# Projection units on the bank of the turns, an earlier output projection, and casts on ScalarE in a two-batch transformer layer

### What is the reference?

```python
residual = x
xn = layernorm(x, ln1_w, ln1_b)
shift_a, scale_a = split(t_emb @ wt_attn + bt_attn)
xn = xn * (1 + scale_a) + shift_a
q, k, v = (heads(xn @ w + b) for w, b in ((wq, bq), (wk, bk), (wv, bv)))
attn = softmax(q @ k.T / sqrt(32))
x = residual + (attn @ v) @ wo + bo
residual = x
xn = layernorm(x, ln2_w, ln2_b)
shift_f, scale_f = split(t_emb @ wt_ffn + bt_ffn)
xn = xn * (1 + scale_f) + shift_f
h = gelu(xn @ w1 + b1)               # 512 -> 2048
x = residual + h @ w2 + b2
```

### What does the change do?

- Seven units (q of four groups, three `o` units) take bank TR between turns; the rest stay on G. The rule of who frees a bank is computed from one list of TR's uses.
- `v` unit (0, 2) goes from the opening to pass 0, `v` unit (1, 1) from pass 1 to pass 0. The `o` units stand in slots 18, 28, 34 and 37 of pass 1 instead of 29, 38, 41 and 44.
- Batch 0's second moments stand in slot 42 instead of 49, its rows in 45 instead of 51, the `f` turns in 51 to 54 instead of 53 to 57, and the first two `up` blocks in 56 to 63 instead of 58 to 63.
- The HI casts of turned rows of batch 1 and of the second norm, and of the first six feed-forward weight pieces, are done by ScalarE; VectorE keeps the subtractions, those of the weights a slot later.

```diff
--- before.py
+++ after.py
@@ -219,22 +219,22 @@
             return [SUB * t + s for s in range(SUB)]
         UNITS = [(-1, "k", 0, 0, whole_slot(9), 40), (-1, "q", 0, 0, whole_slot(10), 44), (-1, "v", 0, 0, [44, 44, 45, 45], 46),
                  (-1, "k", 0, 1, [46] * SUB, 47), (-1, "q", 0, 1, [48, 48, 50, 51], 52), (-1, "v", 0, 1, [52, 53, 54, 55], 56),
-                 (-1, "v", 0, 2, [57, 58, 59, 60], 61),
-                 (0, "k", 0, 2, [0, 0, 1, 2], 3), (0, "q", 0, 2, [5, 5, 6, 7], 8), (0, "v", 0, 3, [11, 11, 12, 13], 14),
-                 (0, "k", 0, 3, [17, 18, 19, 20], 22), (0, "q", 0, 3, [24, 24, 25, 25], 26),
-                 (0, "k", 1, 0, [36, 36, 37, 37], 39), (0, "q", 1, 0, [41, 41, 42, 42], 43), (0, "v", 1, 0, [45, 46, 47, 47], 49),
-                 (0, "k", 1, 1, [51, 52, 53, 54], 55), (0, "q", 1, 1, [57, 57, 58, 58], 59),
-                 (1, "v", 1, 1, [0, 1, 2, 2], 3), (1, "k", 1, 2, [5, 5, 6, 6], 7), (1, "q", 1, 2, [9, 9, 10, 10], 11),
-                 (1, "v", 1, 2, [13, 14, 14, 15], 16), (1, "k", 1, 3, [18, 18, 19, 20], 22), (1, "q", 1, 3, [24, 24, 25, 25], 26),
-                 (1, "o", 0, 0, [29, 29, 30], 30), (1, "v", 1, 3, [32, 33, 34, 35], 36), (1, "o", 0, 1, [38, 38, 39], 39),
-                 (1, "o", 0, 2, [41, 41, 42], 42), (1, "o", 0, 3, [44, 44, 45], 45)]
-        OPENING_UNITS = 7
+                 (0, "k", 0, 2, [0, 1, 1, 2], 3), (0, "q", 0, 2, [3, 3, 4, 5], 6), (0, "v", 0, 2, [5, 6, 7, 8], 9),
+                 (0, "v", 0, 3, [12, 13, 14, 15], 16), (0, "k", 0, 3, [18, 19, 20, 21], 22), (0, "q", 0, 3, [24, 24, 25, 26], 27),
+                 (0, "k", 1, 0, [36, 36, 37, 38], 39), (0, "q", 1, 0, [41, 41, 42, 42], 43), (0, "v", 1, 0, [43, 44, 45, 46], 47),
+                 (0, "k", 1, 1, [49, 50, 51, 52], 55), (0, "q", 1, 1, [57, 57, 58, 59], 59), (0, "v", 1, 1, [60, 61, 62, 62], 63),
+                 (1, "k", 1, 2, [2, 3, 4, 5], 7), (1, "q", 1, 2, [9, 9, 10, 10], 11), (1, "v", 1, 2, [11, 12, 13, 14], 15),
+                 (1, "o", 0, 0, [18, 19, 20], 20), (1, "k", 1, 3, [21, 21, 22, 22], 23), (1, "q", 1, 3, [25, 26, 26, 27], 27),
+                 (1, "o", 0, 1, [28, 29, 30], 30), (1, "v", 1, 3, [31, 32, 33, 34], 35), (1, "o", 0, 2, [34, 35, 36], 36),
+                 (1, "o", 0, 3, [37, 37, 38], 38)]
+        ON_TURNS = {("q", 0, 2), ("q", 1, 0), ("q", 1, 1), ("q", 1, 2), ("o", 0, 0), ("o", 0, 1), ("o", 0, 2)}
+        OPENING_UNITS = 6
 
 
         TURNS = sorted([(SUB * t + (t % 4 == 0), "neg", (t + 2) // NH, (t + 2) % NH // 2)
                         for t in range(0, NH, 2)]
                        + [(19, "x", 1, 0), (21, "x", 1, 1), (27, "x", 1, 2), (30, "x", 1, 3)]
-                       + [(53, "f", -1, 0), (54, "f", -1, 1), (56, "f", -1, 2), (57, "f", -1, 3)])
+                       + [(51, "f", -1, 0), (52, "f", -1, 1), (53, "f", -1, 2), (54, "f", -1, 3)])
 
 
         def pair_step(hp, kt):
@@ -253,17 +253,17 @@
         COPY_AT = {16 * (hp // 2) + (24 if hp % 2 else 16): hp for hp in range(NH)}
         RECIP_AT = {16 * g + 25 + c: (g, c) for g in range(2 * NG) for c in range(SUB)}
         NORM_AT = {16 * g + 29: g for g in range(2 * NG)}
-        ATTN_AT = {31: 0, 46: 1, 62: 2, 78: 3, 110: 4, 113: 5, 126: 6}
+        ATTN_AT = {31: 0, 46: 1, 62: 2, 78: 3, 103: 4, 110: 5, 126: 6}
         LAST = 2 * NG - 1
 
 
         STACK_AT = {-1: {45: [(1, 0)], 47: [(1, 1)], 48: [(1, 2)], 49: [(1, 3)],
                          54: [(1, 4)], 58: [(1, 5)], 60: [(1, 6)], 62: [(1, 7)]},
-                    0: {10: [(0, 8)], 11: [(0, 9)], 19: [(0, 10)], 20: [(0, 11)], 28: [(0, 12)], 29: [(0, 13)],
+                    0: {9: [(0, 8)], 10: [(0, 9)], 19: [(0, 10)], 20: [(0, 11)], 29: [(0, 12)], 30: [(0, 13)],
                         35: [(0, 14)], 36: [(0, 15)], 45: [(1, 0)], 46: [(1, 1)], 51: [(1, 2)], 52: [(1, 3)],
                         61: [(1, 4)], 62: [(1, 5)]},
                     1: {3: [(0, 6)], 4: [(0, 7)], 13: [(0, 8)], 14: [(0, 9)], 19: [(0, 10)], 20: [(0, 11)],
-                        28: [(0, 12)], 29: [(0, 13)], 35: [(0, 14)], 36: [(0, 15)]}}
+                        29: [(0, 12)], 30: [(0, 13)], 35: [(0, 14)], 36: [(0, 15)]}}
 
 
         WARM_UP = 18
@@ -276,8 +276,8 @@
         FW_LOAD_AT = {40: 0, 41: 1, 42: 2, 43: 3, 50: 4, 51: 5, 53: 6, 57: 7, 61: 8, 62: 9}
         FW_SPLIT_AT = {52: 0, 57: 2, 58: 1, 60: 3, 62: 4}
         FIRST_ORDER = [0, 2, 1, 3, 4, 5]
-        UP_AT = {58: (0, [0]), 58.5: (0, [1]), 59: (0, [2]), 59.5: (0, [3]),
-                 61: (1, [0]), 61.5: (1, [1]), 62: (1, [2]), 63: (1, [3])}
+        UP_AT = {56: (0, [0]), 57: (0, [1]), 58: (0, [2]), 59: (0, [3]),
+                 60: (1, [0]), 61: (1, [1]), 62: (1, [2]), 63: (1, [3])}
         F_LAG = 1
 
         SUMS_STEP, RECIP_STEP, NORM_STEP, ATTN_STEP = 1, 1, 2, 3
@@ -299,7 +299,7 @@
         MOMENTS_AT, ROWS_AT = 12, {13: 0, 14: 1, 15: 2, 16: 3}
         RESID_AT = {7: 0, 13: 1, 17: 2, 21: 3}
 
-        MOMENTS2_AT, ROWS2_AT = 49, [51, 51, 52, 52]
+        MOMENTS2_AT, ROWS2_AT = 42, [45, 45, 46, 46]
 
 
         def f_bank(f):
@@ -318,6 +318,9 @@
 
         def unit_bank(i):
 
+            _, kind, bb, n, _, _ = UNITS[i]
+            if (kind, bb, n) in ON_TURNS:
+                return TR
             return SUM if i < OPENING_UNITS and i % 2 else G
 
         def unit_index(kind, b, n):
@@ -326,28 +329,34 @@
                 return 2 * KD * b + 2 * n + (kind == "q")
             return 4 * b + n
 
+        def unit_freed(i):
+
+            _, kind, bb, n, _, _ = UNITS[i]
+            return {"k": qk_lo, "q": qk_lo, "v": v_copied, "o": res_done}[kind], unit_index(kind, bb, n) + 1
+
+        def turn_freed(kind, bb, n):
+
+            return {"neg": neg_copied, "x": xt_copied, "f": ft_copied}[kind], (8 if kind == "neg" else KD) * bb + n + 1
+
+
+        TURN_USES = sorted([(64 * b + when, kind, b + rel, n) for b in range(-1, NB) for when, kind, rel, n in TURNS
+                            if 0 <= b + rel < NB and not (kind == "f" and f_bank(n) is not TR) and not (kind == "x" and b == -1)]
+                           + [(64 * u[0] + u[4][-1], "unit", i, 0) for i, u in enumerate(UNITS) if (u[1], u[2], u[3]) in ON_TURNS])
+
+        def turn_bank_freed(time):
+
+            used = [use for use in TURN_USES if use[0] < time]
+            if not used:
+                return qk_lo, 0
+            _, kind, i, n = used[-1]
+            return unit_freed(i) if kind == "unit" else turn_freed(kind, i, n)
+
         def bank_freed(i):
 
-            back = 2 if i < OPENING_UNITS else 1
-            if i < back:
-                return qk_lo, 0
-            _, kind, bb, n, _, _ = UNITS[i - back]
-            return {"k": qk_lo, "q": qk_lo, "v": v_copied, "o": res_done}[kind], unit_index(kind, bb, n) + 1
-
-        def turn_bank_freed(b, i):
-
-            freed = {"neg": neg_copied, "x": xt_copied, "f": ft_copied}
-            j, back = i - 1, 0
-            while True:
-                if j < 0:
-                    j, back = j + len(TURNS), back + 1
-                _, kind, rel, n = TURNS[j]
-                if b - back < -1:
-                    return freed[kind], 0
-                if not 0 <= b - back + rel < NB or kind == "f" and f_bank(n) is not TR:
-                    j -= 1
-                    continue
-                return freed[kind], (8 if kind == "neg" else KD) * (b - back + rel) + n + 1
+            if unit_bank(i) is TR:
+                return turn_bank_freed(64 * UNITS[i][0] + UNITS[i][4][0])
+            same = [j for j in range(i) if unit_bank(j) is unit_bank(i)]
+            return unit_freed(same[-1]) if same else (qk_lo, 0)
 
         def passes(one_pass):
 
@@ -556,7 +565,7 @@
                                 continue
                             if kind == "neg":
                                 wait(pe, max_done, 32 * (b + rel) + 4 * n + 4)
-                                wait(pe, *turn_bank_freed(b, i))
+                                wait(pe, *turn_bank_freed(64 * b + when))
                                 if (b, when) == (0, 17):
                                     pe.wait_ge(mod_summed, 4)
                                 pe.transpose(TR[0:2 * TT, 0:P], neg_max[:, n % 2].rearrange("p h q -> p (h q)"),
@@ -682,6 +691,11 @@
                         downs(act, j // 2 - FRING + 1)
                     act.activation(r(hi), words, ACT.Copy).then_inc(fw_hi, 1)
 
+                def round_first_fw(j):
+                    hi, _, words = fw_piece(j)
+                    act.wait_ge(fw_landed[j % RAW], DMA * (j // RAW + 1))
+                    act.activation(r(hi), words, ACT.Copy).then_inc(fw_hi_first, 1)
+
                 def copy_condition(i, h):
                     act.wait_ge(t_ready, 2 * i + 2 - h)
                     if i:
@@ -732,6 +746,13 @@
                     wait(act, st_ready, 2 * pair_step(13, TT - 1) + 2)
                     act.activation(f_mod[:, f, :], bank[:], ACT.Identity, bias=mod[:, 1, 1, f, b:b + 1],
```

(38 more changed lines are left out.)

### What did one profiled run look like?

How to read it: one execution, slowest core, us unless ns; L and a number is a source line. 1 busy time by engine, 2 the same in 40 slices (tenths; PEclk the granted TensorE clock), 3 DMA queues, 4 the chain that set the end, 5 groups by cost and what they waited for, 6 DMA issues and landing times.

```text
span 480.6 us, 6995 instructions; the slowest of 8 cores (474.1 to 480.6 us)
## 1 busy us (share of the span) xinstructions
PE 433.7 (90%) x2108; PEld 302.1 (63%) x2108; DVE 274.4 (57%) x370; ACT 175.6 (37%) x248; POOL 132.6 (28%) x82
## 2 busy tenths in 40 slices
PE   6989889985989798989993979999999999999997
PEld 6767645543555464635540445688888888888885
DVE  5264565677375737455486577954545665653433
ACT  0364244543354434453333516322213533333310
POOL 4045127334224334631325306140040001210000
PEclk9999999998899989998998759999999999999999
DMA  7986623223022351402413031262122354332002
GB/s 190 299 302 145 132 99 88 67 57 78 0 67 66 72 148 24 110 2 66 111 45 92 19 88 45 78 230 65 46 87 69 90 181 145 89 109 67 0 0 87
DMA packets 23347, 45.11 MB, mean 94 GB/s; under 512 B 3472, under 2 KB 3600, under 8 KB 23312
## 3 DMA queue, kind: packets, MB, share of 16 engines
q1 hardware_dynamic: 23312, 44.68, 32.7%
HBM read 29.92 MB, written 2.10 MB: 67 GB/s over the span
## 4 chain that ended last, share of the span: by engine, by line
PE 76%; DVE 9%; issue 8%; ACT 3%; DMA 2%; POOL 1%; SPq 0%; DVEq 0%; ACTq 0%; POOLq 0%
PE ps L509 17%; PE ps L441 9%; PE st_pair L630 8%; PE s_pair L630 8%; PE s_pair L548 6%; PE ps L477 5%; PE st_pair L534 5%; PE ps L394 5%; PE ps L451 5%; PE ps L492 2%; DVE recip L901 2%; DVE neg_max L929 1%; DMA xz<-x_part 1%; ACT probs L770 1%; PE ps L516 1%
## 5 line engine op out<-in xcount | busy, mean ns | idle before, releaser
L929 DVE TENSOR_REDUCE neg_max<-s_pair 128x2 f32<-128x1024 f32 x60 | 73.2, 1220 | 74.4 <-PE s_pair L548 65.4
L770 ACT ACTIVATE probs<-st_pair 128x1024 f32<-128x1024 f32 x64 | 65.4, 1022 | 91.9 <-PE st_pair L534 89.6
L1097 POOL TENSOR_TENSOR x_sums<-probs 128x1024 f32<-128x1024 f32 x16 | 38.7, 2420 | 122.7 <-ACT probs L770 112.5
L509 PE MATMUL ps<-xnT,w_ring 128*128 128x512 f32 x192 | 50.5, 411 | 5.0 <-DVE xnT L865 4.2
L548 PE MATMUL s_pair<-stack 96*128 96x512 f32 x120 | 42.7, 437 | 12.8 <-DVE neg_max L929 10.1
L548 PEld LDWEIGHTS s_pair<-stack 96*128 96x128 f32 x120 | 18.8, 190 | 51.1 <-issue 49.9
L534 PE MATMUL st_pair<-stack 97*128 97x512 f32 x128 | 44.7, 432 | 5.5 <-ACT probs L770 4.9
L630 PE MATMUL st_pair<-w_ring,hid 128*128 128x512 f32 x192 | 49.0, 390 | 0.5 <-DVE hid L1031 0.5
L630 PE MATMUL s_pair<-w_ring,hid 128*128 128x512 f32 x192 | 48.8, 389 | 0.0
L1029 DVE CAST hid<-hid_full 128x512 fp32r<-128x512 f32 x32 | 14.9, 465 | 58.6 <-PE s_pair L630 56.8
L1097 POOL TENSOR_TENSOR y_sums<-probs 128x1024 f32<-128x1024 f32 x16 | 38.5, 2406 | 32.9 <-ACT probs L770 16.7
(11 more groups left out here) (140 smaller groups left out, 570.2 us busy)
## 6 DMA issues: line engine op xcount, KB each, us to landing
stack<-staging SPq DMA_DIRECT2D x84, 128.0 KB, 2.4
raw<-w SPq DMA_DIRECT2D x32, 256.0 KB, 2.7
raw_high<-w SPq DMA_DIRECT2D x32, 256.0 KB, 2.8
wt_raw_attn<-wt_attn SPq DMA_DIRECT2D x4, 512.0 KB, 11.0
xz<-x_part SPq DMA_DIRECT2D x2, 1024.0 KB, 11.3
wt_raw_ffn<-wt_ffn SPq DMA_DIRECT2D x4, 512.0 KB, 10.1
stack<-staging_second SPq DMA_DIRECT2D x12, 128.0 KB, 2.3
xz<-x_part SPq DMA_DIRECT2D x2, 512.0 KB, 6.1
```

Source lines behind the costliest of these rows:

```text
L509: last = pe.matmul(HB[i % 2][:], r(w1_ring[:, i % FRING, a, k, :]), r(fnT[b][:, d, k, :]), start=(k == 0 and j == 0), stop=(k == KD - 1 an ...
L770: act.activation(probs[:, mine, :], st_pair[:], ACT.Exp, scale=SCALE).then_inc(full_done, 1)
L929: dve.tensor_reduce(neg_max[:, h // 2 % 2, h % 2, s:s + 2], s_banks(bb, (SUB * h + s) // 2)[1][:], AX.X, ALU.max, negate=True).then_inc(ma ...
L1097: pool.tensor_tensor(y_sums[:] if y else x_sums[:, part], probs[:, 2 * (first % PRING):2 * (first % PRING) + 2, :], probs[:, 2 * (second % ...
```

### How fast was the old version?

| | before |
|---|---|
| time, median of 3 runs | 485.58 us (485.2 to 487.47) |
| the profiled execution's own time | 482.09 us |
| its span, slowest core | 480.6 us |
| TensorE busy | 433.7 us (90%) |
| VectorE busy | 274.4 us (57%) |
| ScalarE busy | 175.6 us (37%) |
| GpSimd busy | 132.6 us (28%) |
| granted TensorE clock, mean of the slowest core | 0.961 |

### Did it help?

The changed kernel takes 468.58 us (median), the kernel before 485.39 us on the same chip.

What follows compares the result with a forecast made beforehand. TensorE was taken to set the time, except in a chain ending the second attention pass, its second part carried nearly alone by VectorE. Gains 6.4 + 2.5 + 2 + 3 - 6 = 7.9 us gave 477.7 us, range 471 to 483.5.

Steps and rivals of the forecast that it cites:

- the mechanism at the end of the second attention pass: End of pass 1: a chain from residual to first feed-forward matmuls makes TensorE wait; earlier output projection and rows shorten it.
- the second bank: Projection units: it removes waits for an evacuation, 2.8 us before the value projections, of which 2 us count.
- The wait for the rows would vanish: End of pass 1: TensorE's 6.4 us wait for batch 0's normalised rows should vanish with output projection and rows earlier.
- The casts on ScalarE and the spread up blocks: End of pass 1: casts leave VectorE, up projection spread over eight slots; 2.5 of 4.2 us split-half waits come back.
- The clock gives back 3 of 6 us: End of pass 1: lower clock costs an estimated 6 us over the stretch; some 3 us come back.
- the forecast's worst case: Emptied slots idle TensorE and halve its clock, crowded pass 0 stalls on the shared bank: 488 us; slower by over 0.5%: 0.08.
- the emptied slots: Pass 1, slots 39 to 50: no filler, so TensorE waits for the exponentials; within the 6 us counted against.
- the moved units cost 6: Pass 0 gains two units, about 3.1 us each; opening and pass 1 lose one each; 6 us against, including emptied slots.
- A net cost of 4 us: Outside the end of pass 1: the second bank's 2 us gain set against the 6 us counted against the change.

### Why the forecast of 477.7 us was wrong

The kernel took 468.6 us instead of the forecast 477.7. The direction was right, and so was the mechanism at the end of the second attention pass (pass 1, 64 slots). One term of the sum was far too small: the second bank was put at 2 us, and beside the new schedule it was worth about 10. Stretches are given below as medians of the eight cores; "the end of pass 1" runs from the exponential of its slot 44 to the first GELU.

**The main cause.** The end of pass 1 is a chain: output projection of batch 0, residual, moments, normalised rows, turn, modulation, split, first matmuls of the feed-forward. The change starts it earlier (the first row 5.3 us behind slot 44 instead of 14.0), and this brings most of the gain: the end of pass 1 takes 33.9 us instead of 45.2, which is 11.3 of 16.8 us. With the new projection units in place and every cast on VectorE, putting moments, rows, turns and up blocks early takes it from 43.4 to 33.5 us and the kernel from 0.9882 to 0.9643 of the kernel before, 11.6 us. With the casts on ScalarE the same move is worth 7.2 us (0.9798 to 0.9649), of which the profiled executions show 3.8 in this stretch. Moments, rows, turns and up blocks were moved together, and how the gain divides among these four was not tried.

**The wait for the rows would vanish (6.4 us).** It did not: TensorE still waits 3.3 us in the profiled core and 1.1 us in six of the eight, for a reason told in the last section.

**The casts on ScalarE and the spread up blocks bring 2.5 us.** The wait for split halves did go, from 4.2 us to nothing, but the casts had no part in it. With every cast back on VectorE the changed kernel kept its time (0.9643 against 0.9649) and waited nowhere for a split half. On the kernel before, the same move of the casts alone is worth 5.0 us (0.9896). It is a second cure for the same chain. With the early end and the casts on VectorE, the four splits of turned rows took 6.2 us from first to last in the profiled core, where the kernel before has 14.7 with other work of VectorE between them. Whether that, or the up blocks' spread over eight slots, ended the wait was not separated.

**The clock gives back 3 of 6 us.** At the end of pass 1 the estimate was right. The kernel before spends 17.1 us there at the lower clock in five of its cores and 20.5 in the other three, and TensorE is busy for 12.3 us of it; the changed kernel spends 6.8, all busy. If half of the busy part is lost, that is 6.2 and 3.4 us, so by this estimate 2.8 came back. With small matmuls in the gaps of the kernel before, at most 3.4 us at the lower clock were left, and this stretch was 3.5 us shorter; the kernel was 5.0 us faster by its ratio, with 2.2 to 7.9 us as the interval. So the lower clock costs time of its own there. This agrees with a rule of the Trainium skill, "TensorE: Matmul & The Clock Gate", section "What's actually happening": the default is the throttled state, and activity releases it. Elsewhere the forecast had nothing for the clock, and it moved both ways: in slots 0 to 44 of pass 1 the 3.4 us at the lower clock went to 0, and in pass 0 they grew from 3.4 to 11.8. There the forecast's worst case, a crowded pass 0 at half clock, came in part.

**These three terms together.** They were put at 6.4 + 2.5 + 3 = 11.9 us, and the stretch gave 11.3. That the sum fits is in part luck. The rows gave 3.1 us in the profiled core and 5.3 in most others, the split halves 4.2, the clock 2.8. The last output projection, 3.0 us of matmuls, left this stretch for an earlier slot, which no term had counted as a gain here. Against these stand new waits in the emptied slots: 0.6 us for the stacked maxima, 1.4 and 0.5 for row maxima, 1.7 for the turn of the last maxima, 4.2 us together in the profiled core. The forecast had expected waits in those slots, but for the exponentials.

**The second bank brings 2 us, and the moved units cost 6.** This is the step that failed. A net cost of 4 us was forecast outside the end of pass 1, and pass 0 with slots 0 to 44 of pass 1 together gained 3.5 us (187.1 to 183.6). The run with all units back on one bank, six of them up to two slots later than in the changed kernel and nothing else altered, splits this net in two:

- The moved units on one bank: 187.1 to 193.5 us, a cost of 6.4. Pass 0 took in two value units, 6.2 us of matmuls. Slots 0 to 44 lost one value unit and took in the last output projection, the same amount. So a cost near 6 was well placed, though the forecast's 6 us also covered the emptied slots at the end.
- The second bank beside them: 193.5 to 183.6 us, a gain of 9.9 and not 2. TensorE was idle for 20.4 us in these two stretches with one bank (14.3 + 6.1) and for 12.0 with two (10.5 + 1.5); the kernel before had 21.5.

By time, the one bank cost 11.8 us (ratio 0.9893 against 0.9649). In its profiled core TensorE waited 11.2 us for evacuations and residuals. The forecast had priced the bank by the 2.8 us of such waits that the kernel before shows ahead of its value projections, as if the units stood still. My reading is that the old places were loose because one bank needs them so: each unit must stand clear of the evacuation of the one ahead. The 9.9 us are the bank's worth for this packed schedule; a schedule drawn up anew for one bank, with the early end, was not tried.

The waits from 162 to 240 us show where slots 0 to 44 of pass 1 gained their 7.9 us. The kernel before had these:

```profile
PE s_pair L548 <- DMA stack<-staging: 2.2, 1, 2.2
PE ps L451 <- DVE staging L891: 1.4, 1, 1.4
PE st_pair L534 <- ACT probs L770: 1.4, 2, 1.0
PE s_pair L548 <- DVE neg_max L929: 1.1, 1, 1.1
PE ps L394 <- DVE staging L891: 0.9, 1, 0.9
```

They add to 7.0 us. The changed kernel has two over the same window:

```profile
PE st_pair L543 <- DMA stack<-rows: 1.2, 1, 1.2
PE ps L450 <- ACT rows L770: 0.6, 1, 0.6
```

The 2.2 us wait for the stacked keys is not the bank's: it is absent with all units on one bank too. Seven of the eight cores of the kernel before had that wait (1.7 to 2.4 us), and in these the clock dropped to its lower level for 3.4 us right behind it, near 165 us; the eighth had neither there, and its clock dropped near 213 us. No core of the changed kernel does so between 130 and 235 us.

### What carries over to other kernels?

Price a second buffer by the schedule it permits, not by the waits in the schedule that had to live without it. Where two edits shorten one chain, forecast them together and test each alone: here the earlier end made the relief of VectorE worthless, though on the old schedule it was worth 5 us. Count for each stretch which matmuls it holds before and after: a stretch can shorten because work left it. And where a gap of TensorE is followed by windows at half clock, the gap costs more than its length; small matmuls into a free bank measure how much. Here that was 3.5 us in the stretch.

### What did the hardware show that was not expected?

The wait for the rows that was left, 3.3 us in the profiled core and 1.1 us in six of the eight, comes from a collision of VectorE with GpSimd. VectorE and GpSimd in the changed kernel, 248 to 255 us (start, us, engine line, out<-in):

```profile
248.13 0.99 DVE L1005 TENSOR_SCALAR staging<-xz,neg_mean,rstd 128x512 f32<-128x512 f32 x2
...
250.18 5.22 DVE L1005 TENSOR_SCALAR staging<-xz,neg_mean,rstd 128x512 f32<-128x512 f32 x2
250.20 2.37 POOL L1119 TENSOR_TENSOR x_sums<-probs 128x1024 f32<-128x1024 f32 x1 [3.85 <-ACT probs L793]
...
252.77 2.34 POOL L1119 TENSOR_TENSOR y_sums<-probs 128x1024 f32<-128x1024 f32 x1 [0.21 <-ACT probs L793]
```

Four equal instructions: the first two take 0.54 us each, the last two 2.67 and 2.63 us, and each of the long ones ends 0.28 us behind the end of a GpSimd addition beside it (252.57 and 255.11). In all eight cores of before the first of the four takes 2.5 us, and the other three 0.53 or 0.54. In the changed kernel the fourth takes 2.6 us in all eight cores, and the third is long as well in two of them, the profiled one among these. So starting the rows earlier only set them against other additions of GpSimd.

The wait of TensorE follows the number of long rows. The changed kernel, the one with its casts back on VectorE and the one with a single bank all have the early end, 24 cores in all. In three of these cores no row is long, and TensorE does not wait for the rows; in twelve one is long, and it waits 1.1 us; in nine two are long, and it waits 3.3 us.

The Trainium skill, "SBUF — State Buffer", section "SBUF: two separate sides", says that VectorE in a mode that uses both its ports and GpSimd take a shared pair of ports as an exclusive lock, for a whole instruction. These rows agree with it: the length is the neighbour's, not a share. In the six cores of the changed kernel with one long row, a GpSimd addition starts while the third row is under way, and that row still takes 0.53 or 0.54 us; the fourth, which finds the addition running, is the long one. The casts vary in the same way, with 0.43 us as the median and up to 2.6 us on VectorE (kernel before); on ScalarE they took 0.61 to 0.64 us. A kernel that kept GpSimd's additions clear of the rows was not tried.
